# X0 copied to DRAM in shifted triples, so that a pair tile is one transfer

### What does this kernel compute?

```python
e = jnp.stack([tbl_f[ids[:, f]] for f in range(39)], axis=1)   # batch 1024 x 39 fields x 16
X0 = Xi = e
for W, b in ((W0, b0), (W1, b1), (W2, b2)):                    # 128 outputs each
    Wr = W.reshape(H, 39, Xi.shape[1])
    Xi = jnp.einsum('hjk,bjd,bkd->bhd', Wr, X0, Xi) + b[None, :, None]
    res.append(Xi.sum(axis=2))
z = jnp.concatenate(res, axis=1)                               # 1024 x 384
h = jnp.concatenate([z, dense_ctx], axis=1)                    # 1024 x 400
h = jnp.maximum(h @ W_top1 + b_top1, 0.0)
h = jnp.maximum(h @ W_top2 + b_top2, 0.0)
y = h @ W_top3                                                 # 1024 x 1
```

### What was edited?

The turned X0 of each half is first written to a scratch tensor in DRAM, `x0t_scratch`, by three transfers, one per shift n of 0, 1, 2: row 3 r + n of the scratch is row r + n of `x0_t`. A tile of three shifts is then 117 rows that follow each other, and is read by one transfer instead of three; the last tile, of two shifts before, now has a third whose weights are zero. The replica `x0_rep` is one transfer that reads each third row three times. The order of a tile's rows changes from shift-major to field-major, and the columns of `v_raw` with it. The replica of chunk 0, which ScalarE issued, is issued by SyncE after the copy has landed.

```diff
-    WRAPPED = FIELDS + SHIFTS - 1
+    WRAPPED = FIELDS + SHIFTS
...
-    ROWS_OF = [n * FIELDS for n in SHIFTS_OF]
+    TILE_ROWS = PER_TILE * FIELDS
+    ROWS_OF = [TILE_ROWS] * PAIR_TILES
+    COPY_ROWS = FIELDS + PER_TILE * (PAIR_TILES - 1)
...
-    X2_LAST_AFTER, X0_AFTER = 9, 11
+    X2_LAST_AFTER, X0_AFTER, X0T_LAST_AFTER = 9, 11, 5
...
+        x0t_dram = nc.dram_tensor("x0t_scratch", [COPY_ROWS * PER_TILE, COLS], f32, kind="Internal").ap()
...
-                    for n in range(SHIFTS_OF[t]):
-                        s = PER_TILE * t + n
-                        sp.dma_start(products[n * FIELDS:(n + 1) * FIELDS, :],
-                                     x0_t[s:s + FIELDS, half * HALF:(half + 1) * HALF]).then_inc(loaded, 16)
+                    r = PER_TILE * PER_TILE * t
+                    sp.dma_start(products[0:TILE_ROWS, :], x0t_dram[r:r + TILE_ROWS, half * HALF:(half + 1) * HALF]
+                                 ).then_inc(loaded, 16)
+
+                def x0t_write(chunk, half):
+                    after(sp, x0t_ready, 4 * chunk + 2 * half + 2)
+                    after(sp, pair_made, PAIR_TILES * (2 * (chunk - 1) + half + 1))
+                    x = slice(half * HALF, (half + 1) * HALF)
+                    for n in range(PER_TILE):
+                        sp.dma_start(x0t_dram[n::PER_TILE, x], x0_t[n:n + COPY_ROWS, x]).then_inc(x0t_out, 16)
 
                 def rep(chunk, half):
-                    after(sp, x0t_ready, 4 * chunk + 2 * half + 2)
+                    after(sp, x0t_out, 16 * PER_TILE * (2 * chunk + half + 1))
                     after(sp, pair_made, PAIR_TILES * (2 * chunk + half))
-                    for n in range(PER_TILE):
-                        sp.dma_start(x0_rep[n * FIELDS:(n + 1) * FIELDS, :],
-                                     x0_t[0:FIELDS, half * HALF:(half + 1) * HALF]).then_inc(rep_in, 16)
+                    rows = bass.AP(tensor=x0t_dram.tensor, offset=half * HALF,
+                                   ap=[[PER_TILE * COLS, FIELDS], [0, PER_TILE], [1, HALF]])
+                    sp.dma_start(x0_rep[:, :], rows).then_inc(rep_in, 16)
...
                 if following:
-                    if layer1:
-                        rep(c + 1, 0)
-                    else:
-                        after(sp, x0t_ready, 2)
+                    x0t_write(c + 1, 0)
+                    rep(c + 1, 0)
                     for i in range(PAIR_TILES):
                         pair_tile(c + 1, i)
+                        if i == X0T_LAST_AFTER:
+                            x0t_write(c + 1, 1)
...
                 def evacuate_x0t(q):
 
                     after(act, x0t_ps, 4 * (c + 1) + q + 1)
-                    if layer1:
-                        for s in range(2):
-                            after(act, pair_in[s], loads(c + 1, s))
-                    after(act, rep_in, 16 * PER_TILE * 2 * (c + 1))
+                    after(act, x0t_out, 32 * PER_TILE * (c + 1))
...
-                    if following and not layer1 and (d, g) == FIRST_REP_AT:
-                        act.wait_ge(x0t_ready, 2)
-                        for n in range(PER_TILE):
-                            act.dma_start(x0_rep[n * FIELDS:(n + 1) * FIELDS, :],
-                                          x0_t[0:FIELDS, 0:HALF]).then_inc(rep_in, 16)
...
+            def v_columns(shift, i0, i1):
+
+                x = TILE_ROWS * (shift // PER_TILE) + shift % PER_TILE
+                return v_raw[:, x + PER_TILE * i0:x + PER_TILE * (i1 - 1) + 1:PER_TILE]
```

More of the change, by code:

```diff
@@ L32, in build_tower @@
     TILE = [(half, t) for half in range(2) for t in range(PAIR_TILES)]
-    SLOT_BEFORE = [16 * sum(SHIFTS_OF[TILE[k][1]] for k in range(i % 2, i, 2)) for i in range(TILES + 2)]
+    SLOT_BEFORE = [16 * len(range(i % 2, i, 2)) for i in range(TILES + 2)]
     RING = 4
@@ L187, in build_tower @@
         more_pairs = x2_r[:, :, :].rearrange("p (s g) h -> p s (g h)", s=2)[0:PER_TILE * FIELDS, :, :]
-        v_raw = x2_s[:, :, :].rearrange("p d h -> p (d h)")[:, 0:SHIFTS * FIELDS]
+        v_raw = x2_s[:, :, :].rearrange("p d h -> p (d h)")[:, 0:PAIR_TILES * TILE_ROWS]
         ring = ctx.enter_context(nc.psum_tensor("ring", [P, RING, BANK], f32))
@@ L197, in pair_slot @@
                 s = i % FIRST_SLOTS
-                count = sum(16 * SHIFTS_OF[k] for k in range(s, i + 1, FIRST_SLOTS))
+                count = 16 * len(range(s, i + 1, FIRST_SLOTS))
                 return pairs[:, s, :] if s < 2 else more_pairs[:, s - 2, :], pair_in[s], count
@@ L201, in pair_slot @@
             return (pairs[:, s, :], pair_in[s],
-                    loads(chunk, s) + SLOT_BEFORE[i] + 16 * SHIFTS_OF[TILE[i][1]])
+                    loads(chunk, s) + SLOT_BEFORE[i] + 16)
         def loads(chunk, s):
-            elsewhere = sum(16 * SHIFTS_OF[i] for i in range(PAIR_TILES) if i % 2 == s and i % FIRST_SLOTS >= 2)
+            elsewhere = 16 * sum(i % 2 == s and i % FIRST_SLOTS >= 2 for i in range(PAIR_TILES))
             return SLOT_BEFORE[TILES + s] * chunk - elsewhere
@@ L227, in build_tower @@
         x0t_ps, x0t_ready, x0_out, xb_in = sem("x0t_ps"), sem("x0t_ready"), sem("x0_out"), sem("xb_in")
+        x0t_out = sem("x0t_out")
         rep_in = sem("rep_in")
@@ L405, in _ @@
             sp.wait_ge(x0_out, 16 * CHUNKS)
+            sp.wait_ge(x0t_out, 32 * PER_TILE * CHUNKS)
         @block.gpsimd
@@ L439, in multiply_pairs @@
                         pool.wait_ge(pair_made, n)
-                    after(pool, rep_in, 16 * PER_TILE * (2 * chunk + half + 1))
+                    after(pool, rep_in, 16 * (2 * chunk + half + 1))
                     after(pool, loaded, count)
@@ L649, in _ @@
             dve.wait_ge(w0_in, 16)
-            nc.vector.tensor_copy(v_raw[:, 0:FIELDS], w0_raw[:, 0:FIELDS * FIELDS:FIELDS + 1])
+            def v_columns(shift, i0, i1):
+                x = TILE_ROWS * (shift // PER_TILE) + shift % PER_TILE
+                return v_raw[:, x + PER_TILE * i0:x + PER_TILE * (i1 - 1) + 1:PER_TILE]
+            nc.vector.tensor_copy(v_columns(0, 0, FIELDS), w0_raw[:, 0:FIELDS * FIELDS:FIELDS + 1])
+            for s in range(SHIFTS, PER_TILE * PAIR_TILES):
+                nc.vector.memset(v_columns(s, 0, FIELDS), 0.0)
             for s in range(1, SHIFTS):
@@ L658, in _ @@
                     last = nc.vector.tensor_tensor(
-                        v_raw[:, s * FIELDS + i0:s * FIELDS + i1],
+                        v_columns(s, i0, i1),
                         w0_raw[:, x:x + step40 * (n - 1) + 1:step40],
@@ L725, in first_pairs @@
                         if g == made_at:
-                            after(dve, rep_in, 16 * PER_TILE * (2 * chunk + half + 1))
+                            after(dve, rep_in, 16 * (2 * chunk + half + 1))
                             after(dve, loaded, count)
```

### What does the profiler show before the change?

The page is one execution under the profiler, slowest core; times in us unless marked ns, Lnnn a source line. Parts: engine busy times, 40 slices in busy tenths (PEclk is TensorE's granted clock), DMA queues, the critical chain, the costliest instruction groups (busy, mean ns, idle before and its releaser), DMA issues.

```text
span 1373.1 us, 23243 instructions
## 1 busy us (share of the span) xinstructions
PE 1270.6 (93%) x6037; PEld 1042.8 (76%) x6037; DVE 1077.7 (78%) x2674; ACT 1039.1 (76%) x3356; POOL 897.4 (65%) x671
## 2 busy tenths in 40 slices
PE   3269999999999999999999999999999999999966
PEld 2247787788878888788878888888878788888855
DVE  3058999878897878878888888878888888879950
ACT  2228988788788878888778877888778878788742
POOL 6678777887678776877668766787768454460001
PEclk8559999999999999999999999999999999999989
DMA  6243222422232222421223222422134122310010
GB/s 223 42 118 69 62 67 72 105 63 52 61 90 61 60 54 70 100 68 46 61 62 92 55 65 72 92 60 55 48 76 95 51 64 69 87 36 8 18 39 0
DMA packets 71116, 92.39 MB, mean 67 GB/s; under 512 B 31776, under 2 KB 53792, under 8 KB 69696
## 3 DMA queue, kind: packets, MB, share of 16 engines
q1 hardware_dynamic: 60836, 87.75, 24.7%
q0 software_dynamic: 9984, 2.58, 2.2%
q10 hardware_dynamic: 156, 0.48, 0.1%
HBM read 21.03 MB, written 10.95 MB: 23 GB/s over the span
## 4 chain that ended last, share of the span: by engine, by line
PE 84%; DVE 6%; POOL 3%; issue 3%; ACT 2%; DMA 1%; ACTq 0%; DVEq 0%; POOLq 0%
PE ring L960 20%; PE ring L962 20%; PE ring L961 19%; PE side L937 5%; PE side L871 5%; PE l_ps L858 4%; PE l_ps L860 4%; PE l_ps L859 4%; POOL e_in L410 3%; DVE x_s L749 2%; PE side L890 2%; DVE terms L794 1%; PE side L899 1%; PE side L921 1%; ACT terms L634 1%
## 5 line engine op out<-in xcount | busy, mean ns | idle before, releaser
L634 ACT ACTIVATE terms<-ring,e_both 128x128 f32<-128x128 f32 x2944 | 837.1, 399 | 215.3 <-PE ring L962 210.8
L960 PE MATMUL ring<-w_hi,x_hi 128*128 128x512 f32 (+1 forms) x1280 | 555.7, 434 | 8.5 <-DVE terms L794 3.3
L794 DVE SCALAR_TENSOR_TENSOR terms<-ring,e_both,terms 128x128 f32<-128x128 f32 x1792 | 508.1, 344 | 57.2 <-PE ring L962 55.1
L962 PE MATMUL ring<-w_hi,x_lo 128*128 128x512 f32 (+1 forms) x1280 | 499.2, 390 | 0.0
L961 PE MATMUL ring<-w_lo,x_hi 128*128 128x512 f32 (+1 forms) x1280 | 497.5, 389 | 0.0
L749 DVE TENSOR_REDUCE x_s<-terms 128x32 f32<-128x800 f32 x512 | 489.2, 977 | 0.8 <-ACT terms L634 0.7
L453 POOL TENSOR_TENSOR pairs_lo<-pairs,pairs_hi 117x1024 fp32r<-117x1024 f32 (+1 forms) x104 | 249.9, 2403 | 229.5 <-ACT pairs_hi L551 229.3
L410 POOL DMA_INDIRECT e_in<-in_tbl,idx x312 | 305.8, 980 | 84.7 <-issue 75.0
L960 PEld LDWEIGHTS ring<-w_hi,x_hi 128*128 128x128 f32 x1280 | 243.1, 190 | 64.0 <-DVE terms L794 12.2
L962 PEld LDWEIGHTS ring<-w_hi,x_lo 128*128 128x128 f32 x1280 | 241.3, 189 | 50.2
L961 PEld LDWEIGHTS ring<-w_lo,x_hi 128*128 128x128 f32 x1280 | 243.8, 190 | 40.0
(11 more groups left out here) (68 smaller groups left out, 614.5 us busy)
## 6 DMA issues: line engine op xcount, KB each, us to landing
pairs<-x_t SPq DMA_DIRECT2D x312, 156.0 KB
x_scratch<-x_s SPq DMA_DIRECT2D x32, 256.0 KB, 2.2
x_r<-x_scratch SPq DMA_DIRECT2D x8, 1024.0 KB, 5.9
x_rep<-x_t SPq DMA_DIRECT2D x45, 156.0 KB
g_t<-in_L_rec_W SPq DMA_DIRECT2D x2, 2496.0 KB, 10.4
e_in<-in_tbl,idx POOLq DMA_INDIRECT x312
x_scratch<-e_both SPq DMA_DIRECT2D x8, 312.0 KB, 8.4
xb<-x_scratch SPq DMA_DIRECT2D x8, 312.0 KB
```

What stands on the lines that cost most here:

```text
L634: last = nc.scalar.activation(term(d, ACT_BEFORE[d][g] + i), twos(ring[:, (GROUPS * d + g) % RING, i * H:(i + 1) * H]), ACT.Copy, scale=sc ...
L794: nc.vector.scalar_tensor_tensor(out=acc, in0=y, scalar=scale_of(j, d), in1=acc, op0=ALU.mult, op1=ALU.add).then_inc(dve_unit, 1)
L960: nc.tensor.matmul(acc, x1_hi[:, x], w1_hi[:, w], start=True, stop=False)
L962: nc.tensor.matmul(acc, x1_lo[:, x], w1_hi[:, w], start=False, stop=True).then_inc(y_group, 1)
```

### What were the times without the change?

| what | value |
|---|---|
| median of 3 runs | 1379.09 us (1376.44 to 1381.31) |
| profiled execution | 1375.05 us, span 1373.1 us |
| mean granted clock of TensorE | 0.971 |
| busy | PE 1270.6 (93%), DVE 1077.7 (78%), ACT 1039.1 (76%), POOL 897.4 (65%) |
| hardware DMA queue of SyncE (q1) | 60836 packets, 87.75 MB, 24.7% of 16 engines |
| chain that ended last | PE 84%, DVE 6%, POOL 3%, issue 3%, ACT 2%, DMA 1% |

### Did it help?

Change in run time: +1.2%.

The changed kernel is slower: 1395.02 us (1393.05 to 1399.21, 8 runs) against 1378.44 us (1375.00 to 1381.31, 8 runs) before, a ratio of 1.0124 with a 95% interval of 1.0107 to 1.0141. That is 16.6 us where 4 were forecast, and outside the range of 1378 to 1391. The profiled execution took 1389.99 us (span 1388.2 us) against 1375.05 us before; it was the fastest of its kernel, so the two traces show 15 of the 16.6 us.

What follows compares the result with a forecast made beforehand. The prediction took TensorE to bound the kernel in steady state. It expected nothing from the steady chunks and plus 4 us from the start, shifting the whole chunk pipeline: 1383.5 us, range 1378 to 1391.

Steps and rivals of the forecast that it cites:

- the size of the copy: Chunk 0's start: three copies to DRAM, 228 KB each, landed at about 65 us, from a 256 KB write's 2.2 us.
- the start: Before TensorE's first product: copy, issue, replica and tile 0 put it near 73 to 74 us against 69.7, plus 4 us.
- the steady chunks: Chunks after the start: nothing expected, as write, replica and tile need some 11 us against some 14 us available.
- The way named for the other side: At the start: replica alone on the queue lands much sooner than 8.03 us, pays for the copy; time stays 1379.

### Why was the prediction wrong?

**Main cause.** The change made the kernel 16.6 us longer (1378.44 to 1395.02 us), because the three copies of X0 to DRAM have 57 rows each and the DMA hardware worked on them with only 3 of its 16 engines. In the trace after, the three transfers show 180 packets, 171 rows and 3 more for each transfer, and 31 engine-microseconds of work in 11.4 us. The wait behind them was 11.23 us. With 60 rows the packets over the rows are 15 for each transfer, the wait was 4.54 us, and the kernel took 1375.33 us, level with the kernel before on the same chip (1375.43 us). With 58 rows they are 2 for each, the wait 16.13 us and the time 1448.52 us. A cost by bytes would have made 60 rows 5% dearer than 57, and 58 only 2%. The counts 3, 15 and 2 are the largest divisors up to 16 of 57, 60 and 58, and 13, counted for the replicas of 39 rows in the kernel before, is that of 39. By the Trainium skill, "DMA: Bandwidth & Descriptors", How many engines (k), a transfer uses the largest number up to 16 that divides the slowest dimension of both its source and its destination. The Trainium skill says there too that on the hardware queues (those of SyncE and ScalarE) these are the lowest-numbered engines, and by that rule three such transfers in a row sit on the same three engines. The traces do not tell the engines apart, but the busy time agrees: 31 engine-microseconds in 11.4 us for all three transfers are the work of fewer than 3 engines.

**The step that failed: the size of the copy.** The forecast had the three copies landed at about 65 us, from a write of 256 KB that landed in 2.2 us. That write is of 128 partitions and, by the count of its packets (528 for 512 pieces), was spread over 16 engines; its time was carried over by bytes to transfers of 57 rows, which had 3. The copy's wait ended at 70.98 us. This one term stood in two steps of the prediction, the start and the steady chunks, and turned both.

**The start.** It was forecast at 4 us, with the first product near 73 to 74 us. The terms named for it (landed at 65, an issue of 0.8 us, about 6 for replica and tile) add up to only 71.8, so 1 to 2 us of that figure had no term behind them. The first product came 7.9 us later (69.71 to 77.62), and the first group of layer 1 came 11.1 us later (99.8 to 110.9), because a second copy lies on this path, which the sum left out: tile 6 of chunk 0 (the seventh) is queued behind the copy of the second half, and landed at 101.67 us. With 60 rows the first product started at 72.02 us, 2.3 us later than before, and the first group of layer 1 at 102.3 us, 2.5 us later. So with a copy on 15 engines, landed at 64.6 us, the terms as named come out almost to the microsecond, and the 4 us were a little too many. That is partly luck: the last of the three copies was issued from 60.06 us on, where the forecast had the issues end at 61.7, and its wait was 4.54 us, where some 3 were left for it. The kernel's median time shows nothing of the 2.5 us. Where those were given back is not settled: the last group of layer 1 started 1.6 us later than before, and the span ended 0.6 us earlier, which is no more than executions of one kernel differ.

**The steady chunks.** Nothing was expected from them, since some 11 us of write, replica and tile stood against some 14 us of slack (the terms named for the start come to 12.6, from the first issue on). The comparison was the right one, with a wrong number in it. In the kernel before, GpSimd came to the first product 14.8 us after the issue of the replicas in five of the seven later chunks, and after 11.8 and 10.2 us in the other two. The need was 12.1 to 12.4 us with 60 rows, where GpSimd had to wait, and 18.3 to 19.7 us with 57. With 60 rows GpSimd's first product of the second chunk started 12.1 us after SyncE began to issue the copies (153.91 to 166.04), and GpSimd had waited 0.36 us. With 57 rows it started 18.85 us after (162.46 to 181.31), GpSimd had waited 7.07 us, ScalarE then 4.70 us for the product, and TensorE 3.4 us for ScalarE. Over the kernel TensorE waited 8.5 us in 7 waits for ScalarE's terms, against 1.0 us in 2 before; half of it fell in that second chunk. With 60 rows in chunk 0's copies alone and 57 in all later ones, this part of the loss stayed and measured 7.6 us (1382.99 against 1375.43).

**What held.** Fewer transfers for a tile bring nothing to the steady chunks, as was said: in the kernel before and in that with 60 rows in each copy, GpSimd waits 2.6 us for tiles after the first chunk and TensorE 1.0 us for ScalarE, and the two kernels take the same time. The way named for the other side, that the replica, alone on the queue, pays for the copy, nearly came about in the kernel with 60 rows: copy, issue and load together took from 60.06 to 71.93 us, against 8.03 us for the replica before. So the load did not pay for the copy at the start, and the whole kernel was as fast as before all the same.

### What carries over to other kernels?

Before a DMA is priced by bytes, look at how many rows it has: a transfer of a row count with no large divisor up to 16 (57, 58) is worked on by 3 or 2 engines, and a few unused rows more (60) can make it 15. The packets of a queue in the DMA view, less the rows, over the number of transfers, gave the number of engines in all three kernels (57, 60 and 58 rows). A load that takes 12 us fits into a slack of 14.8; one that takes 18 to 20 does not, and behind it TensorE waited for ScalarE in five of the seven later chunks, 0.5 to 4.4 us in each.

### What was not expected of the hardware?

- Engines and rows: 4 KB rows from SBUF to DRAM took 0.18 us each on 3 engines and 0.17 on 2, but 0.581 x 16 x 5.3 / 180 = 0.27 us each on 15. Five times the engines therefore cut the wait to 40% (11.23 to 4.54 us) and not to a fifth; issue and landing are in the wait too.
- Reading back from DRAM was quick: after the copy, the stretch from 71 to 80 us moved 202 GB/s on average over all queues, with tiles of 117 rows and the replica, against 138 GB/s from 60 to 70 us before, with 39 rows for each transfer from SBUF. Source, rows and the tiles that wait for a free buffer differ between the two, and no run parts them.
- A short stall of TensorE can cost clock as well. In the second chunk of the changed kernel TensorE stood still for 3.4 us, to 185.87 us; from 186 to 188 us its granted clock was 0.50 (1.2 GHz), from 188 to 190 us 0.67, and from 190 us on 1.00 (2.4 GHz). That is some 3.4 us at the lower clock, and 0.86 from 186 to 198 us, where the kernel before has 1.00. With 58 rows its mean granted clock over the execution was 0.949, against 0.971 before and with 60 rows.
